# A four-layer model on one core: the causal layer's first pass spread over more parts of a mixed stretch

## The chip, the core and the metric

The program runs on one core of a Trainium2 chip. The engines named here are TensorE (PE, with its weight loads PEld), VectorE (DVE), ScalarE (ACT), GpSimd (POOL) and SyncE (SP, which issues most transfers). Each engine takes its instructions in the order of its own queue, and waits at semaphores for the others. The metric is the device time of one execution in microseconds, as the median of several runs.

## What is computed

Four layers follow each other, each as `x = x + s * silu(g)` on a normalised `x` of 4 x 512 tokens of 128 features, where `s` is an attention-like branch and `g` a mixture of experts on the same input. The two layers that matter here are the second and the third.

Layer 1 is causal attention with 16 heads of size 8, and four gated experts of width 704:

```python
scores = jnp.einsum('bhqd,bhkd->bhqk', q, k) * (1.0 / np.sqrt(HD))
scores = scores * causal - (1.0 - causal) * NEG
attn = jax.nn.softmax(scores, axis=-1)
out = jnp.einsum('bhqk,bhkd->bhqd', attn, v)
```

Layer 2 is attention with rotated queries and keys. Its numerator is taken from the rotated ones and its denominator from the plain ones:

```python
att_num = jnp.exp(jnp.einsum('bhqd,bhkd->bhqk', q_rope, k_rope) * scale)
att_den = jnp.sum(jnp.exp(jnp.einsum('bhqd,bhkd->bhqk', q, k) * scale), axis=-1, keepdims=True)
```

Its mixture has eight experts of width 64, two chosen for each token. Layer 0 is a selective scan, layer 3 attention with a distance bias.

## The kernel before

The kernel works on the four sequences of 512 tokens one after the other, with two layers interleaved wherever their dependences allow it. The interleaving is one list of steps, which `flow()` writes by hand. Every engine walks the same list and issues its own part of each step, so the list is the order of every engine's queue, that of the transfers too.

`causal_beside_rope(b)` writes the steps for sequence b = 1, 2, 3 of the causal layer beside sequence c = b - 1 of the rope layer, with what is left of the rope layer's sequence p = b - 2 at its head. The three calls are called stretch 1, 2 and 3 below. Stretch 1 has no sequence p. The steps are named as follows.

- **a0 to a19**, the causal layer's first pass (`("a", 1, b, n)`): TensorE writes masks and scores of one unit into a score slot (lines L1250 and L1267), and VectorE reduces it to negated row maxima (`maxima`, L2124 and L2132). There are five units for each quarter of the heads.
- **mx**: TensorE turns the maxima (L1275) into the bank of slot 0, VectorE copies them in two halves (L2140, L2141), and SyncE sends them to memory and back into the operand rows of the second pass (L2451, then L2455 twice; it waits for each to land). TensorE's transposes wait until all 20 units have been reduced.
- **c0 to c19**, the causal layer's second pass (`("b", 1, b, n)`, L1302 and L1322 on TensorE, L1699 on ScalarE). c0 waits for the maxima's transfer.
- **r0 to r63**, the rope layer's units (`("b", 2, c, n)`): of each quarter of the heads eight sums (TensorE L1312, ScalarE L1688 twice) and then eight probability units (L1316, and L1699 on ScalarE). r0 to r7 are the sums, r8 to r15 the group, of the first quarter. Stretches 2 and 3 begin with the last quarter, r48 to r63, of the sequence before.
- **pv**: values times probabilities (L1346); **bc**: the division by the denominators, at the end of a quarter.
- **f0 to f21** and **dn0 to dn20**: the chunks of the causal layer's mixture. An f is two up-projections on TensorE (L1039, L1042; each shows as two matmuls), a tanh on ScalarE (L1587) and two products on VectorE (L1896, L1902); a dn is the down projection of the chunk before (L1061).
- **t0 to t3**: the tail of a sequence (heads turned, projected, normalised, combined into x, normalised again and turned). VectorE has most of it: L2162 and L1812 to L1816 for t1, L2173 to L1942 and again L1812 to L1816 for t2, L1825 and L1829 for t3. GpSimd makes the reciprocal roots between.
- **q0 to q3** and **v**: the rope layer's four operands (matmul L1209, evacuation by ScalarE at L1675, rotation and splitting in three bf16 parts on VectorE, L2086 to L2097, then six transfers each from SyncE at L2415) and its values (L1215, L2114). q0 needs the x that t3 of the causal layer's sequence before it has made. The `ld` steps load a quarter's operands back into place (L2419, eight transfers each).
- **d4 to d7**: experts of the old rope sequence.

There are two score slots in this part of the program. All a, c and r units take them in turn, in the order of the list, so a unit's matmuls wait until the unit two before it has been read, by VectorE for an a and by ScalarE for the others:

```python
if what in ("a", "b"):
    last_slot = (last_slot + 1) % (3 if spare_banks else 2)
```

The list of a stretch is built from `weave`, which mixes lists evenly, `placed`, which inserts steps at a share of a list, and `later`, which inserts a step at a position. The parts before c0 are: part 1 (a with f0), part 2 (a with f1, f2), part 3 (the last group of the old rope sequence, a, and q0 to v), part 4 (f3 to f6 and a), part 5 (a and the causal layer's next values), the sums (r0 to r7 with f7, f8 and a), and the group (r8 to r15 with f9, f10).

Of the kernel before, what the change touches and what calls it, by code (L numbers as in the profile page):

```python
# [350 lines left out]
def head_items(l, b):  # L351

    return [(what, l, b, n) for what, n in HEAD[l]]
# [136 lines left out]
def weave(*lists):  # L490

    at_ = [((2 * n + 1) / (2 * len(items)), k, n) for k, items in enumerate(lists) for n in range(len(items))]
    return [lists[k][n] for _, k, n in sorted(at_)]


def causal_group(b, g):

    u = [("b", 1, b, 5 * g + n) for n in range(5)]
    pv = [("pv", 1, b, 3 * g + n) for n in range(3)]
    return u[0:4] + pv[0:1] + u[4:5] + pv[1:3], ("bc", 1, b, g)  # L500


def rope_sums(b, g):

    return [("b", 2, b, 16 * g + n) for n in range(8)]


def rope_group(b, g):

    u = [("b", 2, b, 16 * g + 8 + n) for n in range(8)]  # L510
    pv = [("pv", 2, b, 4 * g + n) for n in range(4)]
    return u[0:4] + pv[0:1] + u[4:6] + pv[1:2] + u[6:8] + pv[2:4], ("bc", 2, b, g)


def later(items, item, n=2):

    return items[:n] + (item if type(item) is list else [item]) + items[n:]


def chunks(b, lo, hi):  # L520

    out = []
    for n in range(lo, hi):
        out += [("f", 1, b, n)] + [("dn", 1, b, n - 1)] * (n > 0)
    return out
# [18 lines left out]
def placed(main, *extras):  # L544

    out = []
    for n, item in enumerate(main):
        out.append(item)
        out += [e for at_, e in extras if e and n < at_ * len(main) <= n + 1]
    return out  # L550


def causal_beside_rope(b):

    c, p = b - 1, b - 2
    a = [("a", 1, b, n) for n in range(20)]
    tail1 = [("t", 1, b - 1, k) for k in range(4)]
    tail2 = [("t", 2, p, k) for k in range(4)] if p >= 0 else [None] * 4
    d = [("d2", 2, p, e) for e in range(4, E2)] if p >= 0 else [None] * 4
    head1, head2 = head_items(1, b + 1) if b + 1 < NB else [None] * 5, head_items(2, c)  # L560
    group, bc = rope_group(p, 3) if p >= 0 else ([], None)
    sums = rope_sums(p, 3) if p >= 0 else []
    out = [("ld", 1, b, 3), d[0]]
    out += placed(weave(a[0:4], chunks(b, 0, 1), sums[0:3]), (0.1, tail1[0]), (0.5, tail1[1])) + [d[1]]
    out += placed(weave(a[4:8], chunks(b, 1, 3), sums[3:8]), (0.3, tail1[2]), (1, tail1[3]))
    out += placed(weave(group, a[8:12]), *[(0.2 + 0.19 * n, item) for n, item in enumerate(head2[0:5])])
    out += [("ld", 2, c, 0), ("ld", 2, c, 1)] + later(weave(chunks(b, 3, 6), a[12:14]), bc, 1) + [("f", 1, b, 6), ("dn", 1, b, 5)]
    out += [d[2]] + later(a[14:16], ("v", 1, b, 0), 1) + [d[3]]
    out += weave(rope_sums(c, 0), chunks(b, 7, 9), a[16:20] + [("mx", 1, b, 0)])
    group, bc = rope_group(c, 0)  # L570
    out += placed(weave(chunks(b, 9, 10), group[:4]), (0.1, tail2[0]), (0.7, tail2[1])) + weave(group[4:], chunks(b, 10, 11))
    group, last = causal_group(b, 0)
    out += placed(later(weave(group, chunks(b, 11, 14), rope_sums(c, 1)), bc), (0.2, tail2[2]), (0.5, head2[5]), (0.9, head2[6]))
    group, bc = rope_group(c, 1)
    out += [("ld", 2, c, 2)] + placed(later(weave(group, chunks(b, 14, 16)), last), (0.1, tail2[3]), (0.3, ("mb0", 2, c, 0)),
                                      (0.5, ("mb1", 2, c, 0)), (0.75, ("u2", 2, c, 0)), (0.75, ("u2", 2, c, 1)))
    group, last = causal_group(b, 1)
    sums = rope_sums(c, 2)
    d = [("d2", 2, c, e) for e in range(4)]
    out += later(weave(group, sums[0:4], chunks(b, 16, 18)), bc) + d[0:1]  # L580
    group, bc = causal_group(b, 2)
    out += placed(later(weave(group[:4], sums[4:8]), last), (0.3, d[1]), (0.7, d[2]), (1, d[3]))
    out += placed(weave(group[4:], chunks(b, 18, 20)), (0.5, head1[0])) + [("ld", 2, c, 3)]
    group, last = rope_group(c, 2)
    out += placed(later(weave(group, chunks(b, 20, 22)), bc), (0.4, head1[1]), (0.75, ("u2", 2, c, 2)), (0.75, ("u2", 2, c, 3)))
    group, bc = causal_group(b, 3)
    out += placed(later(group, last), (0.5, ("dn", 1, b, 21))) + head1[2:4] + [bc]
    if b + 1 < NB:
        out += [("ld", 1, b + 1, g) for g in range(3)]
    return [item for item in out if item]  # L590
# [30 lines left out]
def flow():  # L621

    middle, tail = rope_alone()
    out = first_layer(head_items(1, 0)) + causal_alone()
    for b in range(1, NB):
        out += causal_beside_rope(b)
    return out + middle + last_layer(tail)
# [1922 lines left out]
```

## Time and profile before

| | |
|---|---|
| median of 3 runs | 1806.19 us (1805.27 to 1806.52) |
| profiled execution | 1809.45 us, its span 1807.7 us |
| mean granted TensorE clock | 0.888 |
| busy: PE, DVE, ACT, POOL | 1508.9 (83%), 1154.7 (64%), 1075.8 (60%), 191.9 (11%) us |

The span runs from the first to the last instruction. Times in the rows are us from its start, and a number in brackets is the time for which the engine sat idle just before, with what ended it. The granted clock is a share of the full 2.4 GHz; TensorE runs at 1.2 or at 2.4 GHz.

### The profile page before, as it was taken

Reading aid. Unit: us, or ns where it says so; the run is one execution under the profiler, and the core shown is the slowest. Engines: PE = TensorE matmul, PEld = TensorE weight load, DVE = VectorE, ACT = ScalarE, POOL = GpSimd, SP = SyncE. Lnnn points to the kernel's source line nnn. Section 1 sums busy time; section 2 is a strip of 40 time slices with the busy share of each in tenths; the row PEclk is TensorE's granted clock in tenths of the full one; section 3 lists DMA queues with packets and bytes.
Section 4 is the critical chain, followed back from the end, with each engine's and each line's share of the span. In section 5 each row is a group of like instructions: output and inputs, shape, how many; then the busy total and the mean of one; then the engine's idle time right before and its main releaser. Section 6 shows DMA issues by size and latency. Waiting matters only on the chain. (4 is left out here: it accounts for less than half of the span.)

```text
span 1807.7 us, 24122 instructions
## 1 busy us (share of the span) xinstructions
PE 1508.9 (83%) x8656; PEld 768.1 (42%) x8656; DVE 1154.7 (64%) x2283; ACT 1075.8 (60%) x1800; POOL 191.9 (11%) x151
## 2 busy tenths in 40 slices
PE   6999999998789679986889968888677778887887
PEld 3556556564445344442444424443233233322442
DVE  4989999999764863346653466432644758675623
ACT  5798787986024136654366543675376445777686
POOL 1333242332000000000000000000000000000103
PEclk9999999999699889897998978899666769898999
DMA  5423232353301030031200302000243151120102
GB/s 180 125 80 79 75 89 75 83 155 92 111 20 54 23 84 18 3 86 47 60 18 1 88 24 82 20 18 1 74 107 75 35 178 52 44 81 21 36 3 77
DMA packets 93912, 116.32 MB, mean 64 GB/s; under 512 B 10145, under 2 KB 74145, under 8 KB 93409
## 3 DMA queue, kind: packets, MB, share of 16 engines
q1 hardware_dynamic: 92432, 111.36, 21.9%
q0 software_dynamic: 1360, 3.41, 0.7%
q8 instruction: 70, 1.15, 0.3%
q14 instruction: 50, 0.40, 0.1%
HBM read 83.27 MB, written 31.46 MB: 63 GB/s over the span
## 5 line engine op out<-in xcount | busy, mean ns | idle before, releaser
L1699 ACT ACTIVATE scratch<-ps 128x1024 f32<-128x1024 f32 x288 | 286.8, 1021 | 184.1 <-PE ps L1322 72.0
L2132 DVE TENSOR_REDUCE neg_max<-ps 128x2 f32<-128x1024 f32 (+2 forms) x224 | 232.8, 1068 | 94.9 <-PE ps L1267 94.0
L1688 ACT ACTIVATE ps<-ps 128x512 f32<-128x512 f32 x256 | 150.1, 586 | 93.7 <-PE ps L1312 93.3
L1346 PE MATMUL ps<-scratch,values 128*32 128x512 f32 (+3 forms) x1344 | 175.1, 608 | 14.8 <-ACT scratch L1699 9.3
L1988 DVE TENSOR_TENSOR_SCAN scratch<-scratch 128x512 f32<-128x512 f32 x128 | 161.0, 1297 | 9.1 <-ACT scratch L1659 8.9
L1896 DVE SCALAR_TENSOR_TENSOR gated<-tanh,ps 128x512 f32<-128x512 f32 x88 | 60.4, 687 | 140.1 <-ACT tanh L1587 140.0
L1587 ACT ACTIVATE tanh<-ps 128x512 f32<-128x512 f32 x88 | 52.3, 595 | 159.2 <-PE ps L1039 159.0
L1074 PE MATMUL ps<-xnt,weights_even 128*128 128x512 f32 x256 | 127.2, 613 | 20.5 <-ACT hidden_shared L1570 9.5
L1039 PE MATMUL ps<-xnt,weights_odd 128*128 128x512 f32 x176 | 112.2, 724 | 0.0
L2313 POOL TENSOR_SCALAR variance_eps<-mean_var 128x4 f32<-128x4 f32 x20 | 5.3, 263 | 998.8 <-DVE mean_var L1816 998.8
L1042 PE MATMUL ps<-xnt,weights_odd 128*128 128x512 f32 x176 | 101.3, 660 | 10.4 <-DVE values L2114 10.4
L2145 DVE COPY head_out<-ps 128x512 f32<-128x512 f32 x48 | 33.0, 687 | 100.5 <-PE ps L1346 100.4
L1061 PE MATMUL ps<-weights_odd,hidden 128*128 128x128 f32 x640 | 95.0, 293 | 0.0
L1061 PEld LDWEIGHTS ps<-weights_odd,hidden 128*128 128x128 f32 x640 | 81.6, 198 | 29.8 <-issue 27.9
L1312 PE MATMUL ps<-scratch 48*128 48x512 bf16 x256 | 62.0, 456 | 35.5 <-ACT ps L1688 22.5
L1267 PE MATMUL ps<-scratch 52*128 52x256 bf16 (+7 forms) x704 | 89.7, 322 | 0.0
L1074 PEld LDWEIGHTS ps<-xnt,weights_even 128*128 128x128 f32 x256 | 48.1, 193 | 84.7 <-issue 53.1
L2350 POOL TENSOR_TENSOR weights_odd<-weights_odd,scratch 128x512 f32<-128x512 f32 x32 | 65.2, 2038 | 165.6 <-DVE scratch L1995 165.4
L1316 PE MATMUL ps<-scratch 48*128 48x512 bf16 x256 | 55.7, 437 | 30.4 <-DVE neg_max L2132 15.1
L1995 DVE TENSOR_TENSOR scratch<-scratch 128x512 f32<-128x512 f32 x128 | 80.8, 671 | 0.0
L2350 POOL TENSOR_TENSOR scratch<-scratch 128x512 f32<-128x512 f32 x32 | 61.0, 1907 | 132.7 <-DVE scratch L1995 132.6
L1111 PE MATMUL ps<-scratch,consts 128*128 128x512 f32 x128 | 67.5, 609 | 7.9 <-DVE scratch L1995 7.9
(328 smaller groups left out, 2852.8 us busy)
## 6 DMA issues: line engine op xcount, KB each, us to landing
scratch<-state_rows SPq DMA_DIRECT2D x64, 512.0 KB, 4.7
scratch<-parts_scratch SPq DMA_DIRECT2D x288, 96.0 KB, 2.4
parts_scratch<-weights_even SPq DMA_DIRECT2D x168, 128.0 KB, 2.4
weights_odd<-in_l SPq DMA_DIRECT2D x8, 519.5 KB, 6.7
weights_even<-in_l SPq DMA_DIRECT2D x1, 4096.0 KB, 16.2
weights_odd<-in_l SPq DMA_DIRECT2D x1, 4096.0 KB, 13.5
parts_scratch<-gated SPq DMA_DIRECT2D x15, 128.0 KB, 2.4
slots_scratch<-head_out SPq DMA_DIRECT2D x5, 256.0 KB, 5.1
```

The source lines that it names most:

```text
L1039: pe.matmul(ps[:, UP, :], W(l, "w1")[:, P * f:P * (f + 1)], tokens(b), start=True, stop=True)\
L1042: pe.matmul(ps[:, MI, :], W(l, "w3")[:, P * f:P * (f + 1)], tokens(b), start=True, stop=True)\
L1061: mm = pe.matmul(ps[:, YB, P * j:P * (j + 1)], buf[lo:lo + n, P * j:P * (j + 1)], W(l, "w2")[lo:lo + n, P * src:P * (src + 1)], start=(one ...
L1074: pe.matmul(ps[:, up_bank(0, n), :], W(0, "w1")[:, P * f:P * (f + 1)], tokens(n // NF[0]), start=True, stop=True).then_inc(q[0, "up_ready" ...
L1267: mm = pe.matmul(place(col + c0, c1 - c0), lhs, stack_of(l, b, 1 + turn)[p0:p0 + KA[l], s, c0:c1], start=False, stop=True, skip_group_chec ...
L1346: mm = pe.matmul(ps[32 * i:32 * i + 32, PV, q0:q0 + n], (vx[b % 2] if l == 3 else vx[l - 1])[:, c, VW * h:VW * h + 32], grain(l, b, s)[:, ...
L1688: ins = act.activation(bank, bank, ACT.Exp, accum_out=dens[:, j, h:h + 1])
L1699: act.activation(dst, src, ACT.Exp).then_inc(q[l, "exp_done"], 1)
L1988: dve.tensor_tensor_scan(hs[:, g, :], da[n % RING][:, g, :], ub[:, g, :], 0.0, ALU.mult, ALU.add)\
L1995: tt(hc[n % 3][:, g, :], hs[:, g, :], bc_rows[n % RING][:, 1, :], ALU.mult).then_inc(q[0, "hc_ready"], 1)
L2132: ins = dve.tensor_reduce(dst, ps[:, base:base + 2, col:col + n], AX.X, ALU.max, negate=True)
L2350: pool.tensor_tensor(y1[b % 2], y1[b % 2], hc[n % 3][:, 1, :], ALU.add)\
```

## The change

The 20 units of the causal layer's first pass are spread otherwise over the parts of a stretch. Part 1 has 3 of them for 4, part 2 has 2 for 4, part 3 has 3 for 4, part 4 has 3 for 2, part 5 has 2 as before, the sums have 4 as before, but other ones, and the last three units with mx behind them move from the sums into the first half of the group. From r12 on the list is the same as before, and so are the slots.

```diff
-    out += placed(weave(a[0:4], chunks(b, 0, 1), sums[0:3]), (0.1, tail1[0]), (0.5, tail1[1])) + [d[1]]
-    out += placed(weave(a[4:8], chunks(b, 1, 3), sums[3:8]), (0.3, tail1[2]), (1, tail1[3]))
-    out += placed(weave(group, a[8:12]), *[(0.2 + 0.19 * n, item) for n, item in enumerate(head2[0:5])])
-    out += [("ld", 2, c, 0), ("ld", 2, c, 1)] + later(weave(chunks(b, 3, 6), a[12:14]), bc, 1) + [("f", 1, b, 6), ("dn", 1, b, 5)]
-    out += [d[2]] + later(a[14:16], ("v", 1, b, 0), 1) + [d[3]]
-    out += weave(rope_sums(c, 0), chunks(b, 7, 9), a[16:20] + [("mx", 1, b, 0)])
+    out += placed(weave(a[0:3], chunks(b, 0, 1), sums[0:3]), (0.1, tail1[0]), (0.5, tail1[1])) + [d[1]]
+    out += placed(weave(a[3:5], chunks(b, 1, 3), sums[3:8]), (0.3, tail1[2]), (1, tail1[3]))
+    out += placed(weave(group, a[5:8]), *[(0.2 + 0.19 * n, item) for n, item in enumerate(head2[0:5])])
+    out += [("ld", 2, c, 0), ("ld", 2, c, 1)] + later(weave(chunks(b, 3, 6), a[8:11]), bc, 1) + [("f", 1, b, 6), ("dn", 1, b, 5)]
+    out += [d[2]] + later(a[11:13], ("v", 1, b, 0), 1) + [d[3]]
+    out += weave(rope_sums(c, 0), chunks(b, 7, 9), a[13:17])
     group, bc = rope_group(c, 0)
-    out += placed(weave(chunks(b, 9, 10), group[:4]), (0.1, tail2[0]), (0.7, tail2[1])) + weave(group[4:], chunks(b, 10, 11))
+    out += placed(weave(chunks(b, 9, 10), group[:4], a[17:20] + [("mx", 1, b, 0)]), (0.1, tail2[0]), (0.7, tail2[1]))
+    out += weave(group[4:], chunks(b, 10, 11))
```

The order of the first parts in stretch 2, before:

```
d4 a0 t0 r48 a1 f0 t1 r49 a2 r50 a3 d5 r51 a4 f1 r52 t2 a5 dn0 r53 a6 f2 r54 a7 dn1 r55 t3
r56 r57 a8 r58 q0 r59 pv12 a9 q1 r60 r61 pv13 q2 a10 r62 r63 q3 pv14 a11 pv15 v
```

and after:

```
d4 a0 t0 r48 a1 f0 t1 r49 a2 r50 d5 r51 f1 a3 r52 t2 dn0 r53 f2 r54 a4 dn1 r55 t3
r56 r57 a5 q0 r58 r59 pv12 q1 r60 a6 r61 q2 pv13 r62 r63 q3 a7 pv14 pv15 v
```

And from r0 to r12, before:

```
r0 a16 f7 r1 a17 r2 dn6 r3 a18 r4 f8 r5 a19 r6 dn7 mx r7 r8 t0 f9 r9 r10 dn8 t1 r11 pv0 r12
```

and after:

```
r0 f7 a13 r1 r2 dn6 a14 r3 r4 f8 a15 r5 r6 dn7 a16 r7 r8 t0 a17 f9 r9 a18 r10 a19 t1 dn8 r11 mx pv0 r12
```

(here t0 and t1 are the rope layer's tail of the sequence before; stretch 1 has none).

## Rows read from the trace of the kernel before

**Rows 1.** The page of the kernel before: span, a group, a transfer.

```profile
span 1807.7 us, 24122 instructions
...
L1699 ACT ACTIVATE scratch<-ps 128x1024 f32<-128x1024 f32 x288 | 286.8, 1021 | 184.1 <-PE ps L1322 72.0
...
scratch<-parts_scratch SPq DMA_DIRECT2D x288, 96.0 KB, 2.4
```

**Rows 2.** Windows: length, busy us of PE, PEld, DVE, ACT, POOL, clock, DMA, GB/s.

```profile
591.00:656.00 65.00, 43.72 (x214) 23.97 (x214) 52.27 (x102) 8.28 (x14) 2.53 (x4) 0.82 0.27 73
...
800.00:884.00 84.00, 62.08 (x303) 28.85 (x302) 57.84 (x115) 26.08 (x54) 2.53 (x4) 0.79 0.21 57
...
1032.00:1116.00 84.00, 62.61 (x305) 29.05 (x303) 58.15 (x116) 26.08 (x54) 2.53 (x4) 0.79 0.20 57
```

**Rows 3.** Timeline of VectorE in stretch 2: start, length, instruction, [idle before].

```profile
818.69 1.11 DVE L2173 TENSOR_SCALAR branch<-branch,mean_var,rstd 128x128 f32<-128x128 f32 x4
...
824.88 1.19 DVE L2132 TENSOR_REDUCE neg_max<-ps 128x2 f32<-128x1024 f32 x1
827.33 1.29 DVE L2132 TENSOR_REDUCE neg_max<-ps 128x2 f32<-128x768 f32 x2 [1.25 <-PE ps L1267]
829.96 0.69 DVE L1896 SCALAR_TENSOR_TENSOR gated<-tanh,ps 128x512 f32<-128x512 f32 x1 [1.34 <-ACT tanh L1587]
...
833.59 1.11 DVE L1825 TENSOR_SCALAR xn<-x,mean_var,rstd 128x128 f32<-128x128 f32 x4
...
857.81 0.69 DVE L2086 TENSOR_TENSOR weights_even<-weights_even 128x512 f32<-128x512 f32 x1 [3.49 <-ACT weights_even L1675]
...
864.04 0.88 DVE L2114 COPY values<-ps 128x128 f32<-128x128 f32 x4
```

**Rows 4.** Timeline of TensorE in stretch 2, parts 1 to 4.

```profile
814.20 2.07 PE L1039 MATMUL ps<-xnt,weights_odd 128*128 128x512 f32 x2
...
826.14 0.61 PE L1250 MATMUL ps<-consts 128*128 128x128 bf16 x4 [5.56 <-DVE neg_max L2132]
...
854.47 0.61 PE L1316 MATMUL ps<-scratch 48*128 48x512 bf16 x2 [6.26 <-DVE neg_max L2132]
...
867.79 1.12 PE L1039 MATMUL ps<-xnt,weights_odd 128*128 128x512 f32 x2
```

**Rows 5.** Window from v to r0 in stretch 2, columns as in rows 2.

```profile
866.00:884.00 18.00, 16.68 (x99) 11.59 (x97) 13.04 (x27) 1.79 (x3) 0.00 (x0) 0.91 0.37 103
```

**Rows 6.** Timeline of TensorE in stretch 2, sums and group.

```profile
883.10 0.60 PE L1312 MATMUL ps<-scratch 48*128 48x512 bf16 x1
...
899.84 0.39 PE L1316 MATMUL ps<-scratch 48*128 48x512 bf16 x2 [1.25 <-DVE xnt_sequence L2141]
...
908.58 0.39 PE L1316 MATMUL ps<-scratch 48*128 48x512 bf16 x2
...
915.68 0.28 PE L1302 MATMUL ps<-consts 128*128 128x128 bf16 x2
```

**Rows 7.** Timeline of SyncE's transfers in stretch 2.

```profile
866.07 7.64 SPq L2419 DMA_DIRECT2D scratch<-parts_scratch  x16
...
901.29 0.54 SPq L2455 DMA_DIRECT2D scratch<-max_scratch  x2
```

**Rows 8.** Timeline of VectorE in the group of stretch 2.

```profile
906.78 0.69 DVE L2162 TENSOR_TENSOR branch<-ps,xn 128x512 f32<-128x512 f32 x1 [1.78 <-PE ps L1366]
...
908.64 0.38 DVE L1816 BATCH_NORM_AGGREGATE mean_var<-stat 128x2 f32<-128x6 f32 x4
```

**Rows 9.** Timeline of VectorE in stretch 1.

```profile
603.43 0.69 DVE L1896 SCALAR_TENSOR_TENSOR gated<-tanh,ps 128x512 f32<-128x512 f32 x1 [1.31 <-ACT tanh L1587]
...
615.80 1.11 DVE L1825 TENSOR_SCALAR xn<-x,mean_var,rstd 128x128 f32<-128x128 f32 x4
```

**Rows 10.** Timeline of TensorE in stretch 1, r0 and r12.

```profile
655.84 0.39 PE L1312 MATMUL ps<-scratch 48*128 48x512 bf16 x2 [0.27 <-DVE neg_max L2124]
...
680.28 0.39 PE L1316 MATMUL ps<-scratch 48*128 48x512 bf16 x2
```

## The prediction

> **What bounds the kernel now.** I read the page first, for the span [rows 1]; then the three mixed stretches cut into windows, to see which engine is full in which part; then the timelines of VectorE, TensorE and SyncE through stretch 2, instruction by instruction, each laid beside the written order. The chain of the page reaches back only into stretch 3, so for stretches 1 and 2 the waits in the timelines take its place.
>
> The windows [rows 2] show the first part of each stretch, from a0 to r0 of the new sequence: 65 us in stretch 1, and 84 us in each of stretches 2 and 3. VectorE works 52 of 65 and 58 of 84 us there, TensorE 44 and 62 to 63, at a granted clock of 0.82 and 0.79. No engine is full. The reader is to see a ping-pong between two in-order queues. A first-pass unit needs one of two score slots; VectorE gives it back, but VectorE also carries the tail (t1 to t3) and the operands of the rope layer (q0 to q3), in the written order. In stretch 2 the second half of the tail (t2, begun at 818.69) keeps VectorE until a5 at 824.88 [rows 3]. TensorE then sits 5.56 us for that reduction before it can write a6 at 826.14, with the up-matmuls of f2 queued behind a6, and later 6.26 us for a10 [rows 4]. When it resumes, it runs slowly: a pair of up-matmuls takes 2.07 us at 814.20 and 1.12 at 867.79 [rows 4]. So VectorE's chain through t3 and q3 to v sets the end of parts 1 to 3, and the units lengthen it twice: by their own time, and by the waits which VectorE then has for TensorE (1.25 us ahead of a6 [rows 3]).
>
> From v to r0 the bound is another: TensorE works 16.7 of 18 us at 0.91 [rows 5].
>
> **The change, term by term (stretch 2; stretch 3 has the same order and the same length [rows 2]).** Nothing is added or removed: 20 units and one mx stay, and from r12 on the slots and the order are those of before. Of units there are 12 before v now, then 8; part 4 gets 3 for 2, part 5 keeps 2, the sums keep 4 and lose mx, the group gets 3 and mx.
>
> *Parts 1 to 3, ahead of t2.* One unit goes from between t1 and t2: 1.2 us of VectorE [rows 3], and I take 0.8 for the wait ahead of it, between nothing and the 1.25 of a6. -2.0, so t2 starts at 816.7.
>
> *From t2 to t3.* t2 lasts 6.2 us (818.69 to 824.9), t3 begins at 833.59: 8.7 us for a5, a6, f2, a7 and their waits [rows 3]. Afterwards f2 and a4 alone stand between. f2's matmuls no longer follow a unit that waits for t2, so they run under t2; VectorE needs two products of 0.69 [rows 3] and one reduction of 1.2: 2.6 us. -6.1. If f2 were not ready, I would lose its wait again, up to 3 us.
>
> *From t3 to v.* Today 833.59 to 864.04, 30.4 us [rows 3]. One unit fewer lies there (a5, a6, a7 for a8 to a11). The 3.49 us for which VectorE waits for the evacuation of q3 [rows 3] comes from a10: q3's matmul stands behind a rope unit that needs a10's slot. With a6 behind q1's operands, that rope unit goes 1.2 us after them, and q3 then waits for matmuls alone; against that a wait of 2.4 us opens between q0 and q1, where a9 stood. I take -2.4, between -1.2 (one reduction) and -4.7 (reduction and 3.49). Sum of parts 1 to 3: -10.5, from -5.5 (-1.2, -3.1, -1.2) to -13.2 (-2.4, -6.1, -4.7).
>
> The rope operands' transfers come earlier by the same amount and do not bind: the 16 loads begin at 866.07 and take 7.64 us, plus 2.4 to land, and the first eight suffice for r0 at 883.10 [rows 1, 6, 7].
>
> *Parts 4 and 5.* One more unit where TensorE is full: a unit's masks take 0.61 us at the slow clock [rows 4] and its scores about as much (an estimate from their like size), so +1.3 at the slow clock and +0.7 at the full one, which this part mostly has [rows 5]. VectorE has room.
>
> *The sums.* Before, mx ends them: its transposes, and then 1.25 us in which the next unit, at 899.84, waits for VectorE to read the turned maxima [rows 6]. That goes away from here. Four reductions remain, but now a sum's slot follows a reduction twice more, in waits of some 1.7 us each.
>
> *The group.* From r0 to r12 it is 883.10 to 908.58, 25.5 us [rows 6]. Walking the new order with the same durations (1.2 for a sum or a reduction, 1.0 for a probability unit [rows 1], 2.1 for a chunk's two pairs [rows 4]), each unit waiting for the slot two before it, r12 comes 28.2 us after r0: a17, a18, a19 each lengthen TensorE's row by 0.7, and mx follows a19 and, on VectorE, the tail step t1 of the rope layer (906.78 to 909.02, 2.2 us [rows 8]), so that r12, in slot 0, waits until it has read the turned maxima. pv0 covers 1 us of that. +2.7, from +1.0 (TensorE's work alone) to +6 (two chunks at the slow clock: 0.95 us for each pair of matmuls by 2.07 against 1.12 [rows 4], two pairs a chunk).
>
> Behind mx stand on SyncE three transfers and then the eight loads of rope quarter 2. The maxima go out and come back: copied at 899.7, sent back at 901.29 (0.54 us for both), landed 2.4 later at about 904.2, by the time that the loads of the operands take [rows 1, 6, 7]; causal unit c0 runs at 915.68 [rows 6], so 11.5 us of cover. Afterwards the copy ends at r0 + 28.1, lands by 32.6, and c0, 7.1 us after r12 as today, runs at 35.3: cover shrinks to under 3 us, and costs nothing. Were it gone, each us late would be a us of TensorE. The eight loads start a little later than now and are not needed until the third rope quarter. GpSimd's queue, with the normalisation of each tail, keeps its order.
>
> *Stretch 2 and 3:* -10.5 + 0.7 + 2.7 = -7.1 each.
>
> *Stretch 1* has no old rope layer. VectorE is the chain almost without gaps. From the tail to the start of t3 at 615.80 three units fall away (3.7 us), and most of the 1.31 us in which VectorE waits for tanh of f1, whose matmuls stood behind a unit that waited for t1 [rows 9]: -4.7. Between t3 and v, a10 only filled the time in which ScalarE evacuates q2: -0.4. Part 4: +0.7. From r0 to r12, 655.84 to 680.28 or 24.4 us [rows 10]; without the tail of a rope layer the same walk gives 25.9: +1.5. Sum -2.9, from -4.5 to +1.6.
>
> All: 2 x -7.1 - 2.9 = -17.1. The profiled execution took 1809.45 us (span 1807.7 [rows 1], 1.75 around it); it would take 1792.4. It lies 3.3 above the median of 1806.19, so I forecast 1789.
>
> **The clock, weighed.** Taking units out of parts 1 to 3 leaves TensorE with longer idle stretches there: about 5 us ahead of t3's transposes in my walk, where it has units to do now. Rows show what follows such idle time: a pair of up-matmuls among such waits takes 2.07 us at 814.20, and one in the full row from v on 1.12 at 867.79 [rows 4]. I charge nothing for it in parts 1 to 3, as VectorE's chain leads there, and take the same clock as now from v on, since q3, a7, pv and v run in a row ahead of f3. The Trainium skill (TensorE: Matmul & The Clock Gate, section "HAM oscillation — how this bites in real kernels") holds that idle gaps between bursts throw the array back to half rate, so that every burst starts cold; by it alone the change would be paid for in parts 4 to 7, as in rival 2. The trace agrees on the start of a burst, and has not shown it for a whole part here.
>
> **Rivals.**
> 1. *Units were only fill.* If the chain in parts 1 to 3 is really tail, normalisation and operand evacuation, and the waits reappear under other names, only the three units ahead of t3 count: -3.7 for -10.5. With +0.7 and +2.7 that is -0.3 in stretches 2 and 3, and -3.7 + 0.7 + 1.5 = -1.5 in stretch 1, -2 in all: 1804. For it: between q0 and q1, and q2, idle time does reopen. Against it: the 5.56 and 6.26 us name the reductions.
> 2. *Slower: half clock from v on.* Place: f3 to f8. Price: 1.9 us a chunk (0.95 for each pair), six chunks 11.4 us. It decides from 3.7 chunks a stretch, where 7.1 is eaten. In full: 2 x (11.4 - 7.1) + (11.4 - 2.9) = +17, 1823. For it: the longer idle time. Against it: 0.91 in that part now, after similar idle time [rows 5].
> 3. *Maxima late.* c0 waits for the transfers. Cover is under 3 us by my walk; 4 us lost in each stretch would make 1789 + 12 = 1801.
> 4. *More gain.* Upper bounds of parts 1 to 3, lower ones of the group: 2 x (-13.2 + 0.7 + 1.0) - 4.5 = -27.5: 1779.
>
> **Numbers.** Forecast with rival 4 at its end: 0.66. Rival 1: 0.16. Rival 3: 0.06. Rival 2: 0.12. A measurement of this kernel tells 0.2% (3.6 us) from no change. Rival 3 is faster, so faster 0.72; rival 1 mostly within, 0.14; slower 0.14 with rival 2 and the rest of rival 1. The range: the low end is rival 4's 1779. With every bound at its bad end the sum is 2 x (-5.5 + 1.3 + 6) + 1.6 = +5, 1811; I don't expect all of them together, and put the high end at 1806, just past rivals 1 and 3. Outside remain rival 2 and a few hundredths.
>
> **What would show it.** Right: in stretches 2 and 3 the first part falls from 84 us to about 74.5; no wait of TensorE on a reduction over 4 us ahead of t3; VectorE's wait for q3 mostly gone; r0 to r12 lengthened by 1.5 to 3 us; c0 without a wait for the maxima's transfer. Stretch 1 gains some 3 us. Wrong: r0 earlier by under 4 us (rival 1), a granted clock well under 0.91 from v to r0 (rival 2), TensorE waiting at c0 (rival 3).

## The result and the profile after

The changed kernel takes 1800.56 us (median of 20 runs, 1790.39 to 1810.01) where the kernel before took 1805.98 beside it (20 runs, 1802.23 to 1811.25). The ratio is 0.9967, 95% interval 0.9955 to 0.9979: faster by a third of a per cent. The forecast was 1789. The direction was right, and the size about three times too large: 17 us were forecast, some 5.4 came.

Line numbers of the changed kernel are one higher than before from L572 on. From its page, as in [rows 1]:

```profile
span 1798.8 us, 24123 instructions
...
L1700 ACT ACTIVATE scratch<-ps 128x1024 f32<-128x1024 f32 x288 | 286.8, 1020 | 187.9 <-PE ps L1317 76.3
```

The span is 8.9 us shorter in the profiled pair, and an exponential costs what it cost. Where the time went shows when each stretch is cut at units which both kernels have. The windows of the changed kernel, columns as in [rows 2]: first a0 to r0, then r0 to r12, for stretches 1, 2 and 3; the last three are v to r0 in stretch 2, and the first 17 us of stretches 2 and 3.

```profile
589.40:650.40 61.00, 42.30 (x194) 22.92 (x194) 48.40 (x97) 8.28 (x14) 2.53 (x4) 0.78 0.28 78
650.40:682.60 32.20, 25.19 (x122) 11.47 (x120) 15.74 (x22) 16.07 (x39) 0.00 (x0) 0.73 0.00 1
801.00:872.40 71.40, 54.34 (x284) 26.96 (x282) 52.30 (x109) 25.79 (x54) 2.53 (x4) 0.84 0.24 67
872.40:904.80 32.40, 25.05 (x134) 12.74 (x132) 17.98 (x33) 16.56 (x40) 1.26 (x2) 0.79 0.00 1
1027.10:1103.50 76.40, 61.13 (x284) 29.45 (x282) 53.58 (x110) 25.93 (x54) 2.53 (x4) 0.77 0.23 63
1103.50:1133.40 29.90, 22.45 (x134) 10.97 (x132) 16.92 (x31) 16.56 (x40) 1.24 (x2) 0.89 0.00 1
...
854.70:872.40 17.70, 16.39 (x100) 10.98 (x98) 12.16 (x26) 1.79 (x3) 0.00 (x0) 0.92 0.32 95
...
801.00:818.00 17.00, 13.54 (x68) 7.19 (x67) 12.48 (x30) 9.23 (x27) 1.26 (x2) 0.85 0.00 0
1027.10:1044.00 16.90, 14.29 (x52) 7.06 (x52) 9.74 (x23) 6.89 (x19) 1.26 (x2) 0.60 0.01 2
```

The windows of the kernel before, from r0 to r12 in the three stretches:

```profile
655.90:680.30 24.40, 18.88 (x102) 8.26 (x102) 12.15 (x18) 15.55 (x39) 0.00 (x0) 0.93 0.01 3
...
883.90:908.60 24.70, 20.12 (x114) 9.48 (x112) 12.93 (x23) 16.46 (x40) 0.00 (x0) 0.93 0.01 3
...
1115.80:1140.50 24.70, 20.11 (x114) 9.36 (x112) 12.94 (x23) 16.46 (x40) 0.00 (x0) 0.93 0.01 3
```

The first parts of the three stretches gained, in sum, what they were to gain: 65, 84 and 84 us [rows 2] became 61, 71 and 76. From r0 to r12 the change lost much of it again: 24.4, 24.7 and 24.7 became 32.2, 32.4 and 29.9, at a granted clock of 0.73, 0.79 and 0.89 where it was 0.93. A window's time at half clock is 2 x (1 - clock) x its length, as the rate has only two levels: 17, 14 and 7 us of these windows, against 3.4 before.

Stretch by stretch, from the marks themselves (r units by ScalarE's first instruction, a0 by VectorE's), in us:

| | a0 to r0 | r0 to r12 | c0 to the next a0 |
|---|---|---|---|
| before | 64.93, 84.15, 83.85 | 24.44, 24.83, 24.78 | 112.00, 115.94, 108.08 |
| changed | 61.35, 71.61, 76.65 | 32.24, 32.42, 29.95 | 110.79, 114.70, 106.71 |
| difference, summed | -23.3 | +20.6 | -3.8 |

Stretch 3 has no next a0; its last column goes to the end of the causal layer's last exponential (1256.3 and 1247.8). From r12 to c0 it is 7.32 us in both. The three stretches together give -6.6, and the rest of the span -2.3.

TensorE of the changed kernel in stretch 2, to be laid beside [rows 4, 6]:

```profile
812.25 1.13 PE L1040 MATMUL ps<-xnt,weights_odd 128*128 128x512 f32 x2
...
827.03 1.09 PE L1027 MATMUL ps<-consts,branch 128*128 128x128 f32 x4 [5.41 <-DVE branch L1830]
...
842.71 0.61 PE L1317 MATMUL ps<-scratch 48*128 48x512 bf16 x4 [2.46 <-DVE neg_max L2133]
...
871.86 0.37 PE L1313 MATMUL ps<-scratch 48*128 48x512 bf16 x1
...
877.33 0.39 PE L1313 MATMUL ps<-scratch 48*128 48x512 bf16 x2 [2.01 <-DVE neg_max L2133]
877.65 1.85 PE L1062 MATMUL ps<-weights_odd,hidden 128*128 128x128 f32 x8
...
881.88 0.61 PE L1313 MATMUL ps<-scratch 48*128 48x512 bf16 x2 [0.98 <-DVE neg_max L2125]
882.42 2.07 PE L1040 MATMUL ps<-xnt,weights_odd 128*128 128x512 f32 x2
...
888.37 0.61 PE L1313 MATMUL ps<-scratch 48*128 48x512 bf16 x2 [0.99 <-DVE neg_max L2133]
...
893.32 0.39 PE L1317 MATMUL ps<-scratch 48*128 48x512 bf16 x2 [1.26 <-DVE neg_max L2133]
...
904.67 0.39 PE L1317 MATMUL ps<-scratch 48*128 48x512 bf16 x2 [0.99 <-DVE xnt_sequence L2142]
...
911.78 0.29 PE L1303 MATMUL ps<-consts 128*128 128x128 bf16 x2
```

The waits for reductions of 5.56 and 6.26 us [rows 4] are gone from parts 1 to 3. One of 5.41 us, for the rows of t3, stands there now. In the sums TensorE waits four times for a reduction: 2.01 us at r2, then 0.98, 0.99 and 1.26. Right behind the first, the pace halves: the down projection at 877.65 takes 1.85 us, and f8's up-matmuls at 882.42 take 2.07, where f1's at 812.25 took 1.13. In stretch 1 it is the same (1.92 us at r2, then 1.67 for the down projection); in stretch 3, behind a wait of 1.92 us, the down projection still takes 1.16, and the slow rate sets in with the unit behind it.

The kernel before had no wait for a reduction in the sums of stretch 2. It had three for ScalarE, of 0.93, 0.78 and 0.82 us, and the matmuls behind them ran at the full rate:

```profile
888.51 0.39 PE L1312 MATMUL ps<-scratch 48*128 48x512 bf16 x2 [0.93 <-ACT ps L1688]
888.83 1.16 PE L1061 MATMUL ps<-weights_odd,hidden 128*128 128x128 f32 x8
...
891.78 0.39 PE L1312 MATMUL ps<-scratch 48*128 48x512 bf16 x2 [0.78 <-ACT ps L1688]
892.11 1.13 PE L1039 MATMUL ps<-xnt,weights_odd 128*128 128x512 f32 x2
```

Its 3.4 us at half clock come behind r8, which waits 1.25 us for mx [rows 6]: f9's up-matmuls at 900.65 take 1.92.

What VectorE does in the same place, and what it did in parts 1 to 3 (to be laid beside [rows 3]):

```profile
816.70 1.11 DVE L2174 TENSOR_SCALAR branch<-branch,mean_var,rstd 128x128 f32<-128x128 f32 x4
...
825.31 1.10 DVE L1826 TENSOR_SCALAR xn<-x,mean_var,rstd 128x128 f32<-128x128 f32 x4
...
851.84 0.87 DVE L2115 COPY values<-ps 128x128 f32<-128x128 f32 x4
...
873.55 1.12 DVE L1925 SCALAR_TENSOR_TENSOR mixture_sum<-ps,combine,mixture_sum 128x128 f32<-128x128 f32 x4
874.59 0.68 DVE L1897 SCALAR_TENSOR_TENSOR gated<-tanh,ps 128x512 f32<-128x512 f32 x1
875.30 0.69 DVE L1903 SCALAR_TENSOR_TENSOR hidden<-gated,ps 128x512 f32<-128x512 f32 x1
875.90 1.28 DVE L2133 TENSOR_REDUCE neg_max<-ps 128x2 f32<-128x768 f32 x2
880.51 1.22 DVE L2125 TENSOR_REDUCE neg_max<-ps 128x4 f32<-128x1024 f32 x1 [3.33 <-PE ps L1268]
```

The reduction at 875.90 is that of a13, for which r2 waits. It stands in VectorE's queue behind d7's mix (873.55) and f7's two products. The written order does that: `weave` puts f7 ahead of a13 in the sums, so the unit whose slot r2 needs comes last of the four. TensorE ends a13's scores at about 875.1, so by these rows the work ahead accounts for some 0.8 us of r2's wait, and the reduction itself for the rest.

### The profile page after: what moved, and what is told of

Same layout as the page of the kernel before. It is cut to its first block and busy times, and to the rows that moved or that the text cites. A ratio compares the mean times of both kernels' runs of the same rounds, so it can differ in the third digit from the quotient of the medians.

```text
span 1798.8 us, 24123 instructions
## 1 busy us (share of the span) xinstructions
PE 1503.4 (84%) x8656; PEld 768.1 (43%) x8656; DVE 1152.4 (64%) x2283; ACT 1074.5 (60%) x1800; POOL 194.1 (11%) x151
## 5 line engine op out<-in xcount | busy, mean ns | idle before, releaser
L1347 PE MATMUL ps<-scratch,values 128*32 128x512 f32 (+3 forms) x1344 | 175.0, 609 | 14.6 <-ACT scratch L1700 10.1
L1040 PE MATMUL ps<-xnt,weights_odd 128*128 128x512 f32 x176 | 109.5, 708 | 1.5 <-DVE gated L1897 1.5
L1043 PE MATMUL ps<-xnt,weights_odd 128*128 128x512 f32 x176 | 98.2, 642 | 10.7 <-DVE values L2115 10.7
L1062 PE MATMUL ps<-weights_odd,hidden 128*128 128x128 f32 x640 | 99.3, 302 | 0.0
L1062 PEld LDWEIGHTS ps<-weights_odd,hidden 128*128 128x128 f32 x640 | 84.3, 205 | 28.0 <-issue 25.2
L1317 PE MATMUL ps<-scratch 48*128 48x512 bf16 x256 | 57.0, 451 | 27.4 <-DVE neg_max L2133 11.4
```

Of the source, the lines that this page charges most:

```text
L1040: pe.matmul(ps[:, UP, :], W(l, "w1")[:, P * f:P * (f + 1)], tokens(b), start=True, stop=True)\
L1043: pe.matmul(ps[:, MI, :], W(l, "w3")[:, P * f:P * (f + 1)], tokens(b), start=True, stop=True)\
L1062: mm = pe.matmul(ps[:, YB, P * j:P * (j + 1)], buf[lo:lo + n, P * j:P * (j + 1)], W(l, "w2")[lo:lo + n, P * src:P * (src + 1)], start=(one ...
L1347: mm = pe.matmul(ps[32 * i:32 * i + 32, PV, q0:q0 + n], (vx[b % 2] if l == 3 else vx[l - 1])[:, c, VW * h:VW * h + 32], grain(l, b, s)[:, ...
```

## Experiments

Every kernel was timed beside the kernel before on the same chip. Three theories stand in the expectations. **Theory 1**: in the sums a reduction behind a chunk's two products on VectorE holds a slot, TensorE starves there, and with that its clock is lost. **Theory 2**: the three units and mx in the group are the price. **Theory 3**: the granted clock falls in some executions and not in others with the same waits, and that is the price. Unit numbers are those of a stretch (r0 is `("b", 2, c, 0)`).

**The units one place ahead of the chunk.**

```diff
-    out += weave(rope_sums(c, 0), chunks(b, 7, 9), a[13:17])
+    out += weave(rope_sums(c, 0), a[13:17], chunks(b, 7, 9))
```

> Edit: in the sums, each first-pass unit stands ahead of the chunk it now follows (a13 f7 for f7 a13, a15 f8 for f8 a15, a14 ahead of dn6). Theory 1 (a reduction that stands behind a chunk's two products on VectorE holds a slot, TensorE starves for 2 us at r2 and its clock then falls): the 2.0 us wait at r2 goes, the granted clock from r0 to r12 is 0.9 or more, r0 to r12 falls from 30 to 32 us to 28 or less in each stretch, and the time to about 1790. Theory 2 (the three units and mx in the group are the cost, as TensorE's row is full there): r0 to r12 stays at 30 to 32 us, the time at about 1800.

Measured: 1790.93 us, ratio 0.9918 (0.9904 to 0.9933). Windows from r0 to r12:

```profile
649.00:677.40 28.40, 20.99 (x121) 9.23 (x122) 15.41 (x20) 15.74 (x40) 0.00 (x0) 0.94 0.00 1
867.40:896.70 29.30, 22.37 (x133) 10.34 (x133) 17.78 (x32) 16.30 (x40) 1.26 (x2) 0.94 0.00 1
1095.30:1121.90 26.60, 20.68 (x133) 9.98 (x134) 16.72 (x31) 16.35 (x41) 1.26 (x2) 1.00 0.00 0
```

The four units cost the same work; only the order of four pairs differs. The clock is at 0.94 to 1.00, and 10 us are back, though not in each stretch down to the 28 that theory 1 named. The last three units and mx are still in the group, so theory 2 does not explain these 10 us. TensorE's idle time in stretch 2 from r0 to r12 is 6.9 us against 7.3 in the changed kernel: hardly less, but in pieces of at most 1.2 us.

**The last three units and mx in the sums, the group as before.**

```diff
-    out += weave(rope_sums(c, 0), chunks(b, 7, 9), a[13:17])
+    out += weave(rope_sums(c, 0), chunks(b, 7, 9), a[13:20] + [("mx", 1, b, 0)])
-    out += placed(weave(chunks(b, 9, 10), group[:4], a[17:20] + [("mx", 1, b, 0)]), (0.1, tail2[0]), (0.7, tail2[1]))
-    out += weave(group[4:], chunks(b, 10, 11))
+    out += placed(weave(chunks(b, 9, 10), group[:4]), (0.1, tail2[0]), (0.7, tail2[1])) + weave(group[4:], chunks(b, 10, 11))
```

> Edit: the first three parts stay as changed, but a13 to a19 and mx all stand in the sums, and the group is that of the kernel before. Theory 1: sums and units alternate, a13 stands ahead of f7, so no wait on a reduction exceeds 1 us much; r0 to r8 takes 19 to 21 us (17 before, plus three units of 0.7 and one more wait), r8 to r12 the 8.7 us of before; the time is about 1789. Theory 2: the same group, so the same gain, r0 to r12 27 to 28 us, 1789. They differ in r0 to r8 of the changed kernel, which theory 2 leaves as short as before (about 16 us there against 17).

Measured: 1794.48 us (1787.49 to 1802.14), ratio 0.9943 (0.9921 to 0.9965), r0 to r12 28.4, 27.9 and 28.5 us. Seven units in the sums are not slower than four there and three in the group. Both theories named about 1789 for it, and the edit also puts a13 ahead of f7, so this run does not choose between them.

**The group alone.** The kernel before with the group's line of the changed kernel; a17 to a19 and mx leave the sums.

```diff
-    out += weave(rope_sums(c, 0), chunks(b, 7, 9), a[16:20] + [("mx", 1, b, 0)])
+    out += weave(rope_sums(c, 0), chunks(b, 7, 9), a[16:17])
-    out += placed(weave(chunks(b, 9, 10), group[:4]), (0.1, tail2[0]), (0.7, tail2[1])) + weave(group[4:], chunks(b, 10, 11))
+    out += placed(weave(chunks(b, 9, 10), group[:4], a[17:20] + [("mx", 1, b, 0)]), (0.1, tail2[0]), (0.7, tail2[1]))
+    out += weave(group[4:], chunks(b, 10, 11))
```

> Edit: the parts up to r0 as before the change, only a17 to a19 and mx moved from the sums into the group (one unit, a16, is left in the sums). Theory 1: nothing starves in the sums, r0 to r8 falls to about 14 us, r8 to r12 rises from 9 to about 12, r0 to r12 26 to 27 us for 25; time 1806 + 3 x 1.5 = about 1810. Theory 2: the group alone costs the 5 to 8 us of each stretch: r0 to r12 30 us or more, time about 1822.

Measured: 1806.02 us, ratio 0.9998 (0.9988 to 1.0008); r0 to r12 23.35, 26.15 and 26.30 us. The units and mx cost 1.3 and 1.5 us in stretches 2 and 3, and stretch 1 gains 1.1. Theory 2 asked for 1822 and falls; theory 1 named about 1810, 4 us too many.

**The changed kernel once more.** Nothing is edited.

> The changed kernel itself, again. If the order alone sets the loss from r0 to r12, its three lengths repeat within 0.5 us (32.2, 32.4, 29.9). If the granted clock decides (theory 3: the same waits, but the clock falls in some executions and not in others), the lengths differ from those by some us, with the granted clock in the window, and the times spread over 1790 to 1810 as before.

Measured: 1801.06 us (1794.35 to 1809.75, 12 runs), ratio 0.9977 (0.9961 to 0.9992). Windows from r0 to r12:

```profile
652.90:681.30 28.40, 21.14 (x121) 9.98 (x121) 15.34 (x21) 16.07 (x39) 0.00 (x0) 0.88 0.00 1
874.90:909.10 34.20, 26.66 (x133) 13.24 (x134) 17.69 (x32) 16.69 (x41) 1.26 (x2) 0.75 0.00 0
1107.20:1139.10 31.90, 23.77 (x133) 12.28 (x134) 17.66 (x32) 16.57 (x41) 1.26 (x2) 0.84 0.00 1
```

With one and the same order, stretch 1 took 32.2 us at 0.73 in one execution and 28.4 at 0.88 here, and stretch 3 took 29.9 at 0.89 and 31.9 at 0.84. TensorE's idle time there is 7.0 and 7.3, 7.5 and 8.1. The length goes with the clock; the idle time stays about the same.

**Twelve matmuls of constants in the sums.** TensorE alone gets work that changes no wait and no result: it fills six matmuls into the wait at r2, and three each ahead of r4 and r6. The helper `ahead`, not shown, puts steps ahead of the unit that it names (b2 is r2).

```diff
+                    elif what == "fill":
+                        pe.wait_ge(*pv_read)
+                        for _ in range(n):
+                            pe.matmul(ps[:, PV, :], eyeb, c16[:, 0:512], start=True, stop=True, skip_group_check=True)
...
-    out += weave(rope_sums(c, 0), chunks(b, 7, 9), a[13:17])
+    out += ahead(weave(rope_sums(c, 0), chunks(b, 7, 9), a[13:17]), b2=[("fill", 2, c, 6)], b4=[("fill", 2, c, 3)], b6=[("fill", 2, c, 3)])
```

> The changed kernel with twelve matmuls more on TensorE in the sums of each stretch, of constants into the bank of the sums over keys, which nobody reads before it is overwritten (the output is unchanged): six ahead of r2, three ahead of r4, three ahead of r6, 0.22 us each at the full clock, 2.6 us in all. They stand where TensorE idled in the changed kernel (2.01 us at r2, about 1 us at each of the others) and change no wait. Theory 3, the granted clock: TensorE is granted the full rate through the sums and the group, r0 to r12 is 28 to 29 us in each stretch instead of 32.2, 32.4 and 29.9, half clock there under 7 us instead of 17.1, 13.7 and 6.8; time 1790 to 1793, and the runs lie closer together than 1790 to 1810. Theory 1 in its form without the clock, that the wait for a13's reduction behind the two products holds the slot and this alone is the price: the waits are only filled, r0 to r12 stays 30 to 32 us whatever the clock, time 1799 to 1803 with up to 2 us for fillers that fall outside the waits.

Measured: 1790.96 us, ratio 0.9925 (0.9903 to 0.9947). Windows from r0 to r12:

```profile
648.80:676.70 27.90, 22.63 (x132) 10.73 (x133) 15.33 (x21) 15.95 (x39) 0.00 (x0) 0.94 0.00 1
870.80:899.10 28.30, 22.52 (x144) 11.25 (x146) 17.60 (x32) 16.44 (x41) 1.26 (x2) 1.00 0.01 1
1095.90:1124.10 28.20, 22.51 (x144) 11.24 (x145) 16.97 (x32) 16.44 (x40) 1.26 (x2) 1.00 0.00 1
```

More work on TensorE, and r0 to r12 is 4 us shorter in stretches 1 and 2, and 1.7 in stretch 3. Idle time by itself was not the price of these; the clock was.

**The six at r2 alone.** `ahead` and the fill step are those of the twelve.

```diff
-    out += weave(rope_sums(c, 0), chunks(b, 7, 9), a[13:17])
+    out += ahead(weave(rope_sums(c, 0), chunks(b, 7, 9), a[13:17]), b2=[("fill", 2, c, 6)])
```

> The changed kernel with only the six matmuls of constants ahead of r2 (1.3 us in the wait of 2.01 us for a13's reduction; the output is unchanged). If the wait at r2 alone is where the granted clock is lost, this does what the twelve did: r0 to r12 28 to 29 us, half clock 0 to 4 us, time 1790 to 1792. If it is the four waits together: half clock 7 us or more stays, r0 to r12 30 us or more, time 1794 to 1799.

Measured: 1792.39 us (1791.84 to 1796.37), ratio 0.9926 (0.9911 to 0.9942); r0 to r12 27.85, 28.30 and 28.33 us. TensorE in stretch 2 (lines 11 to 15 higher):

```profile
874.61 1.47 PE L1477 MATMUL ps<-consts 128*128 128x512 bf16 x6
876.69 0.39 PE L1324 MATMUL ps<-scratch 48*128 48x512 bf16 x2 [0.61 <-DVE neg_max L2148]
...
880.45 1.12 PE L1051 MATMUL ps<-xnt,weights_odd 128*128 128x512 f32 x2
...
885.05 0.39 PE L1324 MATMUL ps<-scratch 48*128 48x512 bf16 x2 [1.97 <-DVE neg_max L2148]
885.38 1.16 PE L1073 MATMUL ps<-weights_odd,hidden 128*128 128x128 f32 x8
```

The six take 1.47 us of the wait, 0.61 is left, and f8's up-matmuls at 880.45 run in 1.12 us where they took 2.07. Filling this one wait is enough to keep the clock: the waits that are left, 1.19 us at r4 among them, do not lose it in stretches 2 and 3. Yet a wait of 1.97 us at r6 (885.05) is followed by a down projection of 1.16 us, at the full rate: the length of one wait doesn't decide. Theory 1 is right about the place, the wait at r2, and theory 3 about the price, the clock.

**The same twelve in the kernel before.** The edit is that of the twelve matmuls, in the line of the sums of the kernel before.

```diff
-    out += weave(rope_sums(c, 0), chunks(b, 7, 9), a[16:20] + [("mx", 1, b, 0)])
+    out += ahead(weave(rope_sums(c, 0), chunks(b, 7, 9), a[16:20] + [("mx", 1, b, 0)]), b2=[("fill", 2, c, 6)], b4=[("fill", 2, c, 3)], b6=[("fill", 2, c, 3)])
```

> The kernel before with the same twelve matmuls of constants in the sums (six ahead of r2, three ahead of r4, three ahead of r6; the output is unchanged). Its sums hold only 3.4 us at half clock a stretch. If the fillers gain by filling the waits that the change put there, as theory 3 has it, nothing is to be had here: r0 to r12 stays 24.4 to 24.8 us or grows by up to the 2.6 us of the fillers, time 1803 to 1812. If they gain through the clock of what comes later in the stretch, in any kernel: the time falls by 5 us or more, to 1800 or below.

Measured: 1808.21 us, ratio 1.0011 (0.9997 to 1.0025); r0 to r12 24.8, 26.4 and 25.2 us. The fillers gain nothing here; they gained where the change had put the wait.

**The down projections one unit forward.** Real work in place of constants: dn6 ahead of r2, and dn7 ahead of r6.

```diff
+    for n, k in ((6, 2), (7, 6)):
+        out.remove(("dn", 1, b, n))
+        out.insert(out.index(("b", 2, c, k)), ("dn", 1, b, n))
```

> The changed kernel with the second matmuls of chunks 6 and 7 moved one unit forward, dn6 ahead of r2 and dn7 ahead of r6 (1.1 to 1.2 us of TensorE work each that is ready by then); VectorE's and ScalarE's orders stay as they are. The wait of r2 for a13's reduction (2.01 us) is covered by dn6 to about 0.9 us, and a14 and what follows go out about 1 us earlier. Theory 1 without the clock: 0.8 to 1 us a stretch at r2 and nothing or 0.3 us at r6, r0 to r12 31 us, time 1797 to 1798. Theory 3: the shorter wait also keeps the full clock, r0 to r12 about 28.5 us, time 1791 to 1793.

Measured: 1787.90 us (1787.64 to 1799.51), ratio 0.9908 (0.9888 to 0.9928); r0 to r12 28.6, 28.5 and 28.6 us at 0.88, 0.94 and 0.94. TensorE at r2 in stretch 2 (lines 3 higher):

```profile
873.68 1.16 PE L1065 MATMUL ps<-weights_odd,hidden 128*128 128x128 f32 x8
875.77 0.39 PE L1316 MATMUL ps<-scratch 48*128 48x512 bf16 x2 [0.93 <-DVE neg_max L2136]
```

dn6 goes out while a13 is reduced, and the wait is 0.93 us. It does no extra work and beats both kernels. So does the version with the units one place ahead (0.9918); the intervals of the two overlap, and these runs don't choose between them.

**That, and fillers too.** Three matmuls of constants each ahead of dn6, r4 and dn7.

```diff
-    out += weave(rope_sums(c, 0), chunks(b, 7, 9), a[13:17])
+    out += ahead(weave(rope_sums(c, 0), chunks(b, 7, 9), a[13:17]), b2=[("fill", 2, c, 3)], b4=[("fill", 2, c, 3)], b6=[("fill", 2, c, 3)])
     for n, k in ((6, 2), (7, 6)):
...
```

> The changed kernel with the second matmuls of chunks 6 and 7 one unit forward, and three matmuls of constants each ahead of dn6, of r4 and of dn7 (the output is unchanged). If the clock is all that is left to gain in the sums: r0 to r12 from 28.55 us at 3.4 us of half clock to 27.5 to 28 us at none, time 1786 to 1788. If the waits for the reductions and ScalarE's exponentials set the pace: r0 to r12 28.5 us again, 1788; fillers that run past a wait would add up to 0.7 us a stretch, 1790.

Measured: 1791.68 us, ratio 0.9916 (0.9900 to 0.9932); r0 to r12 28.6, 28.65 and 28.5 us, as without the fillers. In stretch 2 TensorE's idle time falls from 6.6 to 4.7 us and nothing is gained. The clock stays at 0.88, 0.94 and 0.94, so the run does not show what full clock would give here; that the hand-over of slots sets the length is likely, and not shown.

**Two attempts at the 5.41 us ahead of t3**, both on the kernel with the units one place ahead (1790.93). One puts ten matmuls of constants ahead of t3, the other moves t3 behind r56 and r57.

```diff
-    out += placed(weave(a[3:5], chunks(b, 1, 3), sums[3:8]), (0.3, tail1[2]), (1, tail1[3]))
+    out += placed(weave(a[3:5], chunks(b, 1, 3), sums[3:8]), (0.3, tail1[2]), (1, ("fill", 2, c, 10))) + [tail1[3]]
```

> The kernel with each of the four units one place ahead of the chunk in the sums (1790.93 us), and ten more matmuls of constants ahead of t3's transposes in each stretch, 2.2 us at the full clock, where TensorE still idles 5.41 us in the second stretch; they write a bank that is overwritten before it is read, the output is unchanged. If the clock lost in parts 1 to 3 (22.3 and 35.1 us at half clock of 71.6 and 76.6 in the changed kernel) starts from this idle time: half clock of a0 to r0 falls by 10 us or more, a0 to r0 to 69 to 72 us in the second and third stretch, time 1784 to 1788. If VectorE and the slots set the pace of these parts, or the clock falls at other waits (t2, the values): a0 to r0 stays 71 to 77, time 1790 to 1792, up to 1 us more if the fillers run past the wait.

```diff
-    out += placed(weave(a[3:5], chunks(b, 1, 3), sums[3:8]), (0.3, tail1[2]), (1, tail1[3]))
-    out += placed(weave(group, a[5:8]), *[(0.2 + 0.19 * n, item) for n, item in enumerate(head2[0:5])])
+    out += placed(weave(a[3:5], chunks(b, 1, 3), sums[3:8]), (0.3, tail1[2]))
+    out += placed(later(weave(group, a[5:8]), tail1[3], 2 if group else 0), *[(0.2 + 0.19 * n, item) for n, item in enumerate(head2[0:5])])
```

> The kernel with the units one place ahead of the chunk in the sums (1790.93 us), and t3 behind r56 and r57 in the second and third stretch instead of ahead of r56. There TensorE waits 5.41 us for VectorE's rows, and r56's slot has been free for some 1.6 us before t3 can start. If TensorE's order is what holds these units: r56 and r57 go out in that wait, ScalarE's exponentials with them, 1 to 1.5 us less in each of the two stretches, time 1787.5 to 1789. If the path goes through t3, the queries and VectorE's split of them: nothing, 1790 to 1791.5. If t3 is held by r57's slot: slower by up to 1 us a stretch, 1793.

Measured: 1790.55 us, ratio 0.9910 (0.9887 to 0.9932), and 1789.80 us, ratio 0.9912 (0.9888 to 0.9936). Neither can be told from 1790.93. With the fillers a0 to r0 is 74.4 us at 0.85 in stretch 2 and 74.2 at 0.86 in stretch 3, where it was 71.9 at 0.84 and 76.6 at 0.78: the clock is higher in sum, and the length is the same. With t3 later it is 71.8 and 72.1 in its one profiled execution, and the median does not show it. So no gain from this wait is shown.

## Why the prediction was wrong

**Parts 1 to 3: the mechanism was right, and the sum came out partly by luck.** In stretch 2, from a0 (800.03 before, 801.07 after, on VectorE) to t2 it is 15.6 us for 18.7, -3.0 for -2.0 forecast. From t2 to t3 it is 816.70 to 825.31, 8.6 us: -6.3 for -6.1. f2's wait went, as forecast. From t3 to the values it is 825.31 to 851.84, 26.5 us: -3.9 for -2.4. All of it makes -13.2 for -10.5, the end that was named as its bound. VectorE's wait for q3 went from 3.49 us [rows 3] to 0.86:

```profile
845.67 0.69 DVE L2087 TENSOR_TENSOR weights_even<-weights_even 128x512 f32<-128x512 f32 x1 [0.86 <-ACT weights_even L1676]
```

In stretch 1, a0 to r0 gave -3.6 for -4.4. Stretch 3 gave only -7.2 for -9.8, with the same order as stretch 2. Of the 5.0 us by which it is the longer one, 3.0 lie ahead of t2, where its first 17 us ran at 0.60 and those of stretch 2 at 0.85 (the last two windows above), and 2.0 between t3 and the values. Summed over the three stretches, a0 to r0 gave -23.3, where the steps gave -24.0: the surplus of stretch 2 and the lack of stretch 3 cancel. In the changed kernel's other profiled execution the three lengths are 61.49, 77.12 and 74.83 us, -19.5 in all. One order varies by some 5 us in one stretch here, and the forecast was right within that.

**Parts 4 and 5: right.** From the values to r0 it is 851.84 to 871.86, 20.0 us for 19.1: +1.0, forecast +0.7. The clock from v to r0 is 0.92, about the 0.91 of [rows 5], so rival 2 did not happen for f3 to f6. Of its place, f3 to f8, only f8 ran at half clock in stretch 2, in the sums.

**c0: right.** The maxima's transfers on SyncE:

```profile
904.55 0.30 SPq L2452 DMA_DIRECT2D max_scratch<-xnt_sequence  x1
906.13 0.54 SPq L2456 DMA_DIRECT2D scratch<-max_scratch  x2
```

c0 runs at 911.78, 5 us behind the end of these issues, and without a wait; r12 to c0 is 7.32 us as before. Rival 3 named 1801, nearly the time that came, by a mechanism that did not happen, and rival 1 named 1804 while its premise, that the units were only fill, is refuted by the 23.3 us. A right time is no evidence for its story.

**From r0 to r12: this is the step that failed.** Forecast were +2.7 in stretches 2 and 3 and +1.5 in stretch 1, 6.9 in all; measured +7.6, +5.2 and +7.8, 20.6 in all. The upper bound of +6, which was set for stretches 2 and 3, was passed in stretch 2, and stretch 1 lost most of all. The walk of the new order took each duration at the full clock, though the bound beside it priced two chunks at half clock; and lost clock was looked for behind the idle time ahead of t3, from v on, and not behind the short waits that the walk itself opened in the sums. The runs divide the 13.7 us that were missed:

- 10.1 us are the clock: with six matmuls in one wait, and everything else the same, the three lengths fall from 32.24, 32.42 and 29.95 to 27.85, 28.30 and 28.33. Each length varies with the execution, but their sum of 94.6 us was 94.5 in the changed kernel's other profiled execution. By the medians of all runs the six matmuls give somewhat less, 0.4% or 7 us (ratios 0.9967 and 0.9926).
- 3.6 us are the walk itself. At this clock r0 to r12 is still 3.4, 3.5 and 3.5 us longer than before, where the walk had 1.5, 2.7 and 2.7. The prediction counted two more slots that follow a reduction; in the trace there are four, at r2, r4, r6 and r8. How the 3.6 us divide among them, and what stands ahead of these reductions on VectorE, was not tried by itself.

Against the 14.4 us (13.7 here and 0.7 in a0 to r0) stand 3.8 us gained from c0 to the next a0 and 2.3 outside the stretches, which were not forecast; so the profiled execution came out some 8 us above its forecast (1800.54 for 1792.4).

**The place of the lost clock.** The prediction gave rival 2, half clock from v to f8, a chance of 0.12. Half clock came one part later, from r2 on, at a third of the price (10.1 us for 3 x 11.4), and behind short waits, not behind the long idle time that the rival named. TensorE does not sit idle for long there; it waits one to two microseconds at a time for its slots. The Trainium skill (TensorE: Matmul & The Clock Gate, section "A second HAM failure mode: psum-queue depth-cycling") describes a kernel whose array idled briefly between groups of matmuls, often enough for its rate to swing between half and full, so that throughput was lost though its median matmul was at the full rate. The trace agrees in part: waits of 0.98 to 2.01 us in the sums, and a clock of 0.79 there; but with waits of up to 1.17 us and the units one place ahead the clock was 0.94. The section of the Trainium skill that the prediction weighed, on gaps between bursts, was held against the 5.41 us ahead of t3; filling 2 us of that wait did not shorten the kernel (1790.55 for 1790.93).

**What stays open.** Why an order loses 7 us at half clock in one stretch and 17 in another, or in the same stretch of another execution, is not settled; nor why a wait of 1.97 us at r6 keeps the full rate when r2's is filled. What the clock needs was not measured here. Why c0 to the next a0 is 1.2 to 1.4 us shorter was not tried either; the changed kernel has some 3 us less at half clock there in each stretch (11.9, 16.1 and 13.7 for 15.5, 19.0 and 17.1).

## What to carry to other kernels

When units are moved into a part in which TensorE is busy most of the time, look at what stands ahead of each unit's reader on the other engine's queue: the slot comes back behind all of it. Price the part at both clocks if the walk opens even short waits there, not only where the longest idle time is. To find out whether a wait or the clock is the price, put matmuls of constants into the wait: if the stretch gets shorter by doing more, it was the clock, and ready work of the same length belongs there. One profiled execution is not enough where the clock varies: two of the same kernel differed by 5 us in one stretch.

## What the runs showed of the hardware

TensorE's total idle time did not predict its clock: from r0 to r12 in stretch 2 it idled 7.3 us at 0.79 in the changed kernel, 6.9 us at 0.94 with the units one place ahead, and 7.1 us at 1.00 with one wait filled. The same program was granted another clock in the same stretch of another execution, and its 20 runs spread over 20 us (1790 to 1810), where 20 of the kernel before spread over 9, and 6 with the six matmuls over 4.5 (1791.84 to 1796.37). Some spread is left elsewhere: with the twelve it was 9 us in 6 runs, and the profiled execution of the kernel with the down projections forward took 1799.51 us, 6.5 more than that with the six matmuls (1792.99), while their three stretches sum to the same 648.0 us, 17.0 less than before (665.0).
